# A windowed-attention network on 8 cores: the band is added by VectorE, the row maximum subtracted by GpSimd, and all four queues are put in another order

## The chip, the cores and the metric

The kernel runs on the 8 cores of one Trainium2 chip. Each core computes its own stretch of tokens, with no exchange. The metric is the device time of the slowest core in microseconds, median over runs. Each core has TensorE (PE, matmuls into PSUM), VectorE (DVE), ScalarE (ACT), GpSimd (POOL, which works on SBUF alone here) and SyncE (SP, which issues the DMAs).

## The reference

A linear-attention layer with norms comes first. Then a six-layer transformer follows (width 128, 16 heads of 64, windows of 32 tokens), whose attention is:

```python
q = l2norm(q) * qs
k = l2norm(k) * ksc
q = q * cos * scale + rotate_half(q) * sin * scale
k = k * cos * inv + rotate_half(k) * sin * inv
...
mask = (it < jb) | (it > jb + w) | (jb == -1)
sim = jnp.einsum('bhwie,bhwje->bhwij', bq, bk2) * QK_SCALE
sim = jnp.where(mask, -jnp.finfo(sim.dtype).max, sim)
attn = jax.nn.softmax(sim, -1)
out = jnp.einsum('bhwij,bhwje->bhwie', attn, bv2)
...
for i in range(DEPTH):
    x = attn_layer(shift_tokens(x), Wqkv[i], q_scale[i], k_scale[i], Wo[i]) + x
    x = ffn_layer(shift_tokens(x), ln_g[i], ln_b[i], W1[i], b1[i], W2[i], b2[i]) + x
```

The feed-forward layer is a layer norm, a gated product with an exact gelu, and a second product. Each query sees its own window of 32 keys and the one before, 64 scores in all, of which the mask (the band) leaves 33.

## The kernel before

A core computes one halo block and then three blocks of 128 tokens in each of six layers, 19 blocks (BLOCKS). The function `layers` runs a software pipeline over them: in step m of 21, block m is projected (keys, queries, values), block m-1 goes through its attention, and block m-2 through output projection and feed-forward. Inside a step each engine has a fixed queue, written out by hand as a list of calls per engine. Engines wait for each other by counting semaphores. Steps 3 to 18 hold all three parts.

Most work is done in halves of 512 columns (8 heads). Three PSUM tiles of two banks each (`tile`) rotate over nine uses, by the table `USES`: name, lag in steps, tile number. `wait_free` makes the first writer of a use wait for the readers of the use before it on that tile.

The names that matter:

- `project` (L785): keys, queries, values. `square` (L995, ScalarE) squares a half of keys or queries; `fold` (L1383, GpSimd) and `norm_square` (L1179, VectorE) add the squares up; `clamp` (L1200, VectorE, a 128x32 SBUF operation), `log_squares` and `find_roots` (L1072 and L1080, ScalarE) and `polish` (L1204, L1206, L1209, VectorE) make of them the reciprocal roots.
- `turn_cos` (L1162), `turn_sin` (L1174), `add` (L1372, GpSimd), `scale` (L1390, GpSimd): the rotation, and the scaling by the root.
- `turn_k`, `turn_q` (L795): transposes on TensorE. `copy_k` (L983, ScalarE), `copy_k2` (L1187, VectorE), `copy_q` (L1020): their moves to SBUF.
- `score` (L833 and L839): a band matmul of 128x512 (the identity times the mask in bf16), on which the products of queries and keys are accumulated.
- `largest` (L1234) and `take_max` (L1242), both on VectorE and both from PSUM; `exp` (L1014, ScalarE); `turn_probs` (L795), `copy_probs` (L1027), `attend` (L854), `sums` and `invert` (L1251 and L1257, the row sum and its reciprocal), `weigh` (L1264, VectorE), `turn_attn` (L795), `copy_attn` (L1034), `out_project` (L874).
- Feed-forward: `residual1` (L1271), `stage2` (L1042 and L1043), `ff_center` (L880), `ff_square` (L1052 and L1053), `ff_var` (L886), `ff_log` and `ff_find_root` (L1084 and L1091), `ff_polish`, `spread_rstd` (L891), `ff_norm` (L1278), `ff_affine` (L1060), `ff_up` (L903), `ff_gelu` (L1099), `ff_gate` (L1286), `ff_down` (L915). ScalarE loads the gelu table behind the root (L1064) and the exponential table behind the gelus (L1068).

The third `ff_up` writes the PSUM bank from which the first one's result is read, and so waits for the first gate:

```python
if t == 2:
    pe.wait_ge(S["gated"], 3 * f + 1)
```

The cosine product of a half is made only when that half has been squared:

```python
dve.wait_ge(S["tabled"], n + 1)
dve.wait_ge(S[f"{use}_squared"], 2 * n + half + 1)
```

Of the kernel before, what the change touches and what calls it, by code (L numbers as in the profile page):

```python
# [139 lines left out]
class Kept:  # L140
# [3 lines left out]
    def __init__(self, nc, ctx):  # L144
# [7 lines left out]
        self.ident16 = sb("ident16", [P, P], BF16)  # L152
        self.window16 = sb("window16", [P, 3, 2 * WIN], BF16)
# [47 lines left out]
def linear_attention(nc, x_in, wqv_in, lin_w_in, square_in, weights, kept, x1, x0T, xT, square, center_w, eps):  # L201
# [8 lines left out]
    with ExitStack() as ctx:  # L210
# [156 lines left out]
        def _(act):  # L367
# [77 lines left out]
            act.wait_ge(weights.tables_loaded, 16 * weights.TABLES)  # L445
            act.activation(kept.ident16[:, :], ident, ACT.Copy)
            act.activation(kept.window16[:, :, :], weights.window[:, :, :], ACT.Copy)
# [160 lines left out]
def layers(nc, weights, kept, x0T, xT, ident, mean_w, center_w, eps):  # L608

    with ExitStack() as ctx:  # L610
# [6 lines left out]
        def psum(name, cols):  # L617
# [4 lines left out]
        mid, kT, vtok, vwin, ident16, window16 = (  # L622
            kept.mid, kept.kT, kept.vtok, kept.vwin, kept.ident16, kept.window16)
# [40 lines left out]
            "maxed max_taken summed inverted weighted residual1 hatted gated x_ready "  # L664
# [32 lines left out]
        def parity_loads(layer, each):  # L697
# [4 lines left out]
        USES = (("k", 0, 1), ("kT", 1, 0), ("qT", 1, 2), ("q", 0, 0), ("scores", 1, 1),  # L702
                ("v", 0, 2), ("pT", 1, 1), ("attn", 1, 0), ("attnT", 1, 2))
# [3 lines left out]
                   "scores": (("max_taken", 2),), "pT": (("pT_copied", 2),), "attn": (("weighted", 2),),  # L707
# [69 lines left out]
        def _(pe):  # L777
# [41 lines left out]
            def score(n, half):  # L819
# [8 lines left out]
                if n == HALO:  # L828
# [90 lines left out]
            for m in range(STEPS):  # L919
                if has(m):  # L920
                    project(m, 1, "k", 0)
                if has(m - 2):
                    turn_attn(m - 2, 1)
                if has(m - 1):
                    turn_k(m - 1, 0)
                    turn_k(m - 1, 1)
                if has(m - 2):
                    out_project(m - 2)
                if has(m):
                    project(m, 1, "k", 1)  # L930
                if has(m - 1):
                    turn_q(m - 1, 0)
                if feeds(m - 2):
                    ff_center(m - 2)
                if has(m):
                    project(m, 0, "q", 0)
                if feeds(m - 2):
                    ff_var(m - 2)
                if has(m):
                    project(m, 0, "q", 1)  # L940
                if has(m - 1):
                    turn_q(m - 1, 1)
                if feeds(m - 2):
                    spread_rstd(m - 2)
                if has(m - 1):
                    score(m - 1, 0)
# [3 lines left out]
                if has(m - 1):  # L950
                    score(m - 1, 1)
                if feeds(m - 2):
# [6 lines left out]
                if has(m - 1):  # L959
# [4 lines left out]
                    turn_attn(m - 1, 0)  # L964

        @block.scalar
        def _(act):
# [17 lines left out]

            def carry_halo(half):

                act.activation(kT[0:DH, pairs_of(half), 0, 0:WIN], k_turned(0, 0, half)[:, :, P - WIN:P], ACT.Copy)\
                   .then_inc(S["halo_carried"], 1)
# [113 lines left out]
            for m in range(STEPS):  # L1103
                if has(m):
                    stage(m)
                if has(m - 2):
                    copy_attn(m - 2, 0)
                if has(m):
                    square(m, 1, "k", 0)
                if has(m - 2):  # L1110
                    copy_attn(m - 2, 1)
                if has(m - 1):
                    copy_k(m - 1, 0)
                    copy_k(m - 1, 1)
                if m == 1:
                    carry_halo(0)
                    carry_halo(1)
                if feeds(m - 2):
                    stage2(m - 2)
# [418 lines left out]
```

## Time and profile before

| what | value |
|---|---|
| median of 3 runs | 447.06 us (447.0 to 447.84) |
| the profiled execution | 447.06 us, span of its slowest core 445.3 us |
| spans of the 8 cores | 442.2 to 445.3 us |
| TensorE matmul busy | 389.2 us, 87% of the span |
| VectorE busy | 327.9 us, 74% |
| ScalarE busy | 302.5 us, 68% |
| GpSimd busy | 289.9 us, 65% |
| granted TensorE clock, mean of the core | 0.954 (1.0 in the steady steps) |

Busy shares are averages over start, steady steps and drain. Matmuls are pipelined and their ends are modelled, so the start of the next row says more than the end of one. The steady steps, from about 100 to 395 us, are where nearly all of the time goes.

### The profile page before, as it was taken

Reading aid. Unit: us, or ns where it says so; the run is one execution under the profiler, and the core shown is the slowest. Engines: PE = TensorE matmul, PEld = TensorE weight load, DVE = VectorE, ACT = ScalarE, POOL = GpSimd, SP = SyncE. Lnnn points to the kernel's source line nnn. Section 1 sums busy time; section 2 is a strip of 40 time slices with the busy share of each in tenths; the row PEclk is TensorE's granted clock in tenths of the full one; section 3 lists DMA queues with packets and bytes.
Section 4 is the critical chain, followed back from the end, with each engine's and each line's share of the span. In section 5 each row is a group of like instructions: output and inputs, shape, how many; then the busy total and the mean of one; then the engine's idle time right before and its main releaser. Section 6 shows DMA issues by size and latency. Waiting matters only on the chain. (4 is left out here: it accounts for less than half of the span.)

```text
span 445.3 us, 11463 instructions; the slowest of 8 cores (442.2 to 445.3 us)
## 1 busy us (share of the span) xinstructions
PE 389.2 (87%) x4118; PEld 275.5 (62%) x4118; DVE 327.9 (74%) x786; ACT 302.5 (68%) x686; POOL 289.9 (65%) x281
## 2 busy tenths in 40 slices
PE   1782689999999999999999999999999999998764
PEld 0441246667776767667776766777676667767543
DVE  4675578969778786977878796787879687785522
ACT  4436356477776777877678777777777777776634
POOL 9574698876676767567676656767666776765001
PEclk9885769999999999999999999999999999999986
DMA  5991041240735414462326434073440404123000
GB/s 95 245 308 48 0 96 40 58 96 2 155 107 120 107 38 95 144 143 66 80 49 189 97 97 96 13 199 81 115 110 10 97 9 90 37 60 78 21 0 18
DMA packets 94061, 39.06 MB, mean 88 GB/s; under 512 B 82104, under 2 KB 92086, under 8 KB 93238
## 3 DMA queue, kind: packets, MB, share of 16 engines
q1 hardware_dynamic: 93574, 37.82, 35.2%
q10 hardware_dynamic: 432, 0.52, 0.9%
q8 instruction: 33, 0.54, 0.5%
q14 instruction: 22, 0.18, 0.1%
HBM read 18.21 MB, written 0.20 MB: 41 GB/s over the span
## 5 line engine op out<-in xcount | busy, mean ns | idle before, releaser
L785 PE MATMUL tile<-wqkv,xs 128*128 128x512 f32 x228 | 117.9, 619 | 6.3 <-issue 4.6
L1383 POOL TENSOR_TENSOR squares<-squares 128x512 f32<-128x512 f32 x76 | 76.1, 1003 | 65.9 <-ACT squares L995 62.9
L1390 POOL TENSOR_TENSOR rot<-rot,root 128x512 f32<-128x512 f32 x76 | 77.7, 1043 | 39.7 <-DVE root L1209 39.5
L1372 POOL TENSOR_TENSOR rot<-rot,rot_sin 128x512 f32<-128x512 f32 x76 | 95.0, 1272 | 0.0
L1162 DVE TENSOR_TENSOR rot<-tile,table 128x512 f32<-128x512 f32 x76 | 52.5, 691 | 19.8 <-issue 12.0
L1174 DVE TENSOR_TENSOR rot_sin<-tile,table 128x256 f32<-128x256 f32 x152 | 56.7, 414 | 0.0
L995 ACT ACTIVATE squares<-tile 128x512 f32<-128x512 f32 x76 | 45.1, 593 | 16.1 <-PE tile L785 15.5
L1187 DVE COPY kT<-tile 64x512 f32<-64x512 f32 x38 | 26.3, 694 | 33.4 <-PE tile L795 32.9
L785 PEld LDWEIGHTS tile<-wqkv,xs 128*128 128x128 f32 x228 | 37.7, 197 | 21.0 <-issue 18.9
L795 PEld LDWEIGHTS tile<-square,rot 128*128 128x128 f32 x304 | 36.9, 144 | 21.2 <-issue 21.0
L795 PE MATMUL tile<-square,probs 128*128 128x128 f32 x304 | 44.5, 278 | 5.8 <-DVE probs L1264 1.8
L795 PEld LDWEIGHTS tile<-square,probs 128*128 128x128 f32 x304 | 33.2, 141 | 25.3 <-issue 11.4
L854 PE MATMUL tile<-vwin,pT 128*32 128x128 f32 x1216 | 39.1, 281 | 6.1 <-ACT pT L1027 5.9
L795 PE MATMUL tile<-square,rot 128*128 128x128 f32 x304 | 43.7, 277 | 0.0
L839 PE MATMUL tile<-kT,qT 128*32 128x128 f32 x1216 | 41.1, 276 | 0.0
L854 PEld LDWEIGHTS tile<-vwin,pT 128*32 128x32 f32 x1216 | 34.0, 113 | 10.6 <-issue 9.6
L874 PE MATMUL pm_a<-attnT,wo 128*128 128x128 f32 x304 | 38.5, 280 | 0.7 <-issue 0.7
L839 PEld LDWEIGHTS tile<-kT,qT 128*32 128x32 f32 x1216 | 30.9, 109 | 11.9 <-issue 11.9
L874 PEld LDWEIGHTS pm_a<-attnT,wo 128*128 128x128 f32 x304 | 35.4, 191 | 4.0 <-issue 3.8
L1099 ACT ACTIVATE gate<-pm_a,b 128x128 f32<-128x128 f32 (+1 forms) x36 | 13.2, 366 | 28.7 <-PE pm_a L903 27.4
L1034 ACT ACTIVATE attnT<-tile 128x512 f32<-128x512 f32 x38 | 22.6, 596 | 14.8 <-PE tile L795 14.8
L1264 DVE TENSOR_TENSOR probs<-tile,rinv 128x512 f32<-128x512 f32 x38 | 26.0, 691 | 5.5 <-PE tile L854 5.1
(134 smaller groups left out, 677.3 us busy)
## 6 DMA issues: line engine op xcount, KB each, us to landing
vwin<-vtok SPq DMA_DIRECT2D x114, 128.0 KB, 3.0
wqkv<-in_wqkv SPq DMA_DIRECT2D x6, 1536.0 KB, 8.7
vwin<-vtok SPq DMA_DIRECT2D x76, 64.0 KB, 2.2
wo<-in_wo SPq DMA_DIRECT2D x6, 512.0 KB, 5.2
w<-in_w SPq DMA_DIRECT2D x6, 341.0 KB, 3.1
scales<-in_scales SPq DMA_DIRECT2D x1, 768.0 KB
w<-in_w SPq DMA_DIRECT2D x12, 64.0 KB
x<-in_x SPq DMA_DIRECT2D x4, 128.0 KB, 5.8
```

The source lines that it names most:

```text
L785: pe.matmul(dst[:, c * 512:(c + 1) * 512], xs1[:, n % 2, :], wqkv[:, layer % 2, k * INNER + c * 512:k * INNER + (c + 1) * 512], start=True ...
L795: last = pe.transpose(dst[:, f * P:(f + 1) * P], src[:, f * P:(f + 1) * P], ident)
L839: last = pe.matmul(pair[rows, :, :], qT[:, u, f, rows], kT[:, f, :, before(n, w):before(n, w) + 2 * WIN], start=False, stop=True, skip_gro ...
L854: last = pe.matmul(dst[rows, 2 * f * DH:2 * (f + 1) * DH], pT[:, u, f, rows], vwin[:, u, w, f, :, :], start=True, stop=True)
L874: last = pe.matmul(p_wo, wo[:, layer % 2, f, :], attnT[:, f, :], start=(f == 0), stop=(f == FT - 1))
L995: act.activation(squares[:, k, c * 512:(c + 1) * 512], tile(use, n)[:, c * 512:(c + 1) * 512], ACT.Square).then_inc(S[f"{use}_squared"], 1)
L1162: dve.tensor_tensor(rot[:, n % 2, k, heads_of(half), :, :].rearrange("p h a d -> p h (a d)"), tile(use, n)[:, bank(half)].rearrange("p (h ...
L1174: dve.tensor_tensor(rot_sin[:, k, heads_of(half), a, :], v[:, :, 1 - a, :], bcast(sin, 1, HEADS // 2), ALU.mult).then_inc(S[f"{use}_turned ...
L1187: dve.tensor_copy(kT[DH:P, pairs_of(half), 1, keys_at(n):keys_at(n) + P], k_turned(n, 1, half))\
L1372: pool.tensor_tensor(r, r, rot_sin[:, k, heads_of(half), :, :].rearrange("p h a d -> p (h a d)"), ALU.add)\
L1383: pool.tensor_tensor(kept_part, kept_part, added_part, ALU.add).then_inc(S[f"{use}_folded"], 1)
L1390: pool.tensor_tensor(r, r, bcast(root[:, n % 2, heads], 2, DH), ALU.mult)\
```

## The change

`score` loses the band matmul, and with it go the two bf16 tensors that ScalarE filled ahead of the loop. A new function `add_band` on VectorE adds the fp32 mask to the scores as it moves them from PSUM to the SBUF tensor `probs`. `largest` then reads `probs`, and `take_max` moves to GpSimd, in place on `probs`. The tile of the scores is free after `add_band`. The table `USES` and the lists of calls on TensorE, ScalarE, VectorE and GpSimd are written in another order.

```diff
-        USES = (("k", 0, 1), ("kT", 1, 0), ("qT", 1, 2), ("q", 0, 0), ("scores", 1, 1),
-                ("v", 0, 2), ("pT", 1, 1), ("attn", 1, 0), ("attnT", 1, 2))
+        USES = (("attnT", 2, 2), ("k", 0, 1), ("kT", 1, 2), ("q", 0, 0), ("qT", 1, 1), ("scores", 1, 2), ("v", 0, 1), ("pT", 1, 2), ("attn", 1, 0))
...
-                m = window16[:, 0 if n == HALO else 2 if place_of(n) <= 0 else 1, :]
-                pe.matmul(dst[:, 512 * half:512 * (half + 1)], ident16[:, :], bcast(m, 1, FT), start=True, stop=False,
-                          skip_group_check=True)
...
-                                         start=False, stop=True, skip_group_check=True)
+                                         start=True, stop=True)
...
+            def add_band(n, half):
+
                 dve.wait_ge(S["scores_done"], 2 * n + half + 1)
                 if n >= 2:
-                    dve.wait_ge(S["max_taken"], 2 * (n - 2) + half + 1)
...
                     dve.wait_ge(S["aT_done"], 2 * (n - 2) + half + 1)
+                m = window[:, 0 if n == HALO else 2 if place_of(n) <= 0 else 1, :]
                 dve.tensor_tensor(probs[:, n % 2, heads_of(half), :],
                                   tile("scores", n)[:, bank(half)].rearrange("p (h k) -> p h k", k=2 * WIN),
-                                  bcast(rowmax[:, n % 2, heads_of(half)], 2, 2 * WIN), ALU.subtract)\
-                   .then_inc(S["max_taken"], 1)
+                                  bcast(m, 1, HEADS // 2), ALU.add).then_inc(S["banded"], 1)
+
+            def largest(n, half):
+                dve.wait_ge(S["banded"], 2 * n + half + 1)
+                if n >= 2:
+                    dve.wait_ge(S["max_taken"], 2 * (n - 2) + half + 1)
+                dve.tensor_reduce(rowmax[:, n % 2, heads_of(half)], probs[:, n % 2, heads_of(half), :],
+                                  AX.X, ALU.max).then_inc(S["maxed"], 1)
...
+            def take_max(n, half):
+                pool.wait_ge(S["maxed"], 2 * n + half + 1)
+                p = probs[:, n % 2, heads_of(half), :]
+                pool.tensor_tensor(p, p, bcast(rowmax[:, n % 2, heads_of(half)], 2, 2 * WIN), ALU.subtract)\
+                    .then_inc(S["max_taken"], 1)
```

GpSimd's list in a step is now: three `add`, `tables`, four `scale`, two `fold`, two `take_max`, one `add`. On ScalarE the second `copy_probs` of a block stands behind the `stage` of the next step, and `copy_v`, `log_squares` and `find_roots` behind it.

TensorE's queue from the last query transposes of a step to the value projection, before (tile is the rotating PSUM tile, pm_a and pm_b the feed-forward ones, xn the normed input of `ff_up`):

```order
L795 MATMUL tile<-square,rot 128x128 x4
L891 MATMUL pm_b<-square,ff_root 128x128
L833 MATMUL tile<-window,ident 128x512
L839 MATMUL tile<-kT,qT 32x128 x16
L903 MATMUL pm_a<-xn,w 128x128 x2
L903 MATMUL pm_b<-xn,w 128x128 x2
L833 MATMUL tile<-window,ident 128x512
L839 MATMUL tile<-kT,qT 32x128 x16
L903 MATMUL pm_a<-xn,w 85x128 x2
L785 MATMUL tile<-wqkv,xs 128x512 x2
```

and now:

```order
L789 MATMUL tile<-square,rot 128x128 x4
L779 MATMUL tile<-wqkv,xs 128x512
L830 MATMUL tile<-kT,qT 32x128 x16
L882 MATMUL pm_b<-square,ff_root 128x128
L830 MATMUL tile<-kT,qT 32x128 x16
L894 MATMUL pm_a<-xn,w 128x128 x2
L894 MATMUL pm_b<-xn,w 128x128 x2
L894 MATMUL pm_a<-xn,w 85x128 x2
L779 MATMUL tile<-wqkv,xs 128x512 x2
L906 MATMUL pm_b<-hid,w 128x128 x3
```

The two band matmuls are gone, and the second score block, which stood between the second and the third `ff_up`, stands ahead of the first.

VectorE's queue from the end of the maxima of a step to the weighting of the attention output, before:

```order
L1242 TENSOR_TENSOR probs<-tile,rowmax 128x512
L1179 TENSOR_REDUCE ss<-squares 128x16
L1174 TENSOR_TENSOR rot_sin<-tile,table 128x8x32 x2
L1295 SCALAR_TENSOR_TENSOR xT<-pm_b,cols,mid 128x128
L1200 TENSOR_SCALAR ss_clamped<-ss 128x32
L1251 TENSOR_REDUCE rowsum<-probs 128x16
L1257 RECIPROCAL rinv<-rowsum 128x16
L1204 TENSOR_TENSOR root_step<-root 128x32
L1206 SCALAR_TENSOR_TENSOR root_step<-root_step,ss_clamped 128x32
L1209 SCALAR_TENSOR_TENSOR root<-root_step,root 128x32
L1264 TENSOR_TENSOR probs<-tile,rinv 128x512 x2
```

and now:

```order
L1269 SCALAR_TENSOR_TENSOR hid<-pm_a,b,gate 85x128
L1163 TENSOR_REDUCE ss<-squares 128x16
L1158 TENSOR_TENSOR rot_sin<-tile,table 128x8x32 x2
L1278 SCALAR_TENSOR_TENSOR xT<-pm_b,cols,mid 128x128
L1234 TENSOR_REDUCE rowsum<-probs 128x16
L1163 TENSOR_REDUCE ss<-squares 128x16
L1183 TENSOR_SCALAR ss_clamped<-ss 128x32
L1240 RECIPROCAL rinv<-rowsum 128x16
L1247 TENSOR_TENSOR probs<-tile,rinv 128x512 x2
L1187 TENSOR_TENSOR root_step<-root 128x32
L1189 SCALAR_TENSOR_TENSOR root_step<-root_step,ss_clamped 128x32
L1192 SCALAR_TENSOR_TENSOR root<-root_step,root 128x32
```

The clamp (ss_clamped) and the second sum of squares stood ahead of, and now stand behind, the row sum, and the reciprocal and the weighting follow the clamp. The polish (root_step, root) comes after the weighting now.

ScalarE's queue behind the staging of the feed-forward input, to the first gelu, before:

```order
L995 ACTIVATE squares<-tile 128x512
L1052 ACTIVATE xcsq<-pm_a 128x128
L1053 ACTIVATE xc<-pm_a 128x128
L1020 ACTIVATE qT<-tile 128x512
L995 ACTIVATE squares<-tile 128x512
L1084 ACTIVATE var_log<-variance 128x1
L1091 ACTIVATE ff_root<-var_log 128x1
L1064 ACT_TABLE_LOAD
L1060 ACTIVATE xn<-xhat,cols 128x128
L995 ACTIVATE squares<-tile 128x512
L1020 ACTIVATE qT<-tile 128x512
L1099 ACTIVATE gate<-pm_a,b 128x128
```

and now:

```order
L984 ACTIVATE squares<-tile 128x512
L1041 ACTIVATE xcsq<-pm_a 128x128
L1042 ACTIVATE xc<-pm_a 128x128
L974 ACTIVATE kT<-tile 64x4x128
L1009 ACTIVATE qT<-tile 128x512
L1073 ACTIVATE var_log<-variance 128x1
L1009 ACTIVATE qT<-tile 128x512
L1080 ACTIVATE ff_root<-var_log 128x1
L1053 ACT_TABLE_LOAD
L984 ACTIVATE squares<-tile 128x512
L1049 ACTIVATE xn<-xhat,cols 128x128
L1088 ACTIVATE gate<-pm_a,b 128x128
```

Before, the two key copies came ahead of the staging, and the last square and the last query copy behind xn, the affine. Now the key copies are behind the staging (the first of them is the row just ahead of those shown), and the last square and both query copies ahead of the affine.

## Rows read from the trace of the kernel before

**Rows 1.** Timeline of TensorE, first and last step marker: start us, us, instruction.
```profile
100.59 0.38 PE L833 MATMUL tile<-window,ident 128*128 128x512 bf16 x1
...
394.66 0.38 PE L833 MATMUL tile<-window,ident 128*128 128x512 bf16 x1
```

**Rows 2.** Timeline of TensorE, one step; idle time and releaser in brackets.
```profile
241.40 0.67 PE L903 MATMUL pm_a<-xn,w 128*85 128x128 f32 x4
...
243.62 0.83 PE L915 MATMUL pm_b<-hid,w 128*128 128x128 f32 x6
244.56 1.08 PE L795 MATMUL tile<-square,probs 128*128 128x128 f32 x8
245.97 1.95 PE L854 MATMUL tile<-vwin,pT 128*32 128x128 f32 x64 [0.33 <-ACT pT L1027]
248.00 0.63 PE L795 MATMUL tile<-square,probs 128*128 128x128 f32 x4
...
250.77 2.02 PE L874 MATMUL pm_a<-attnT,wo 128*128 128x128 f32 x16
...
257.02 0.49 PE L891 MATMUL pm_b<-square,ff_root 128*128 128x128 f32 x2 [0.31 <-DVE ff_root L1209]
257.34 0.38 PE L833 MATMUL tile<-window,ident 128*128 128x512 bf16 x1
257.65 1.08 PE L839 MATMUL tile<-kT,qT 128*32 128x128 f32 x32
258.66 0.71 PE L903 MATMUL pm_a<-xn,w 128*128 128x128 f32 x4
```

**Rows 3.** Groups by line: count | busy us, mean ns | idle before, releaser.
```profile
L1162 DVE TENSOR_TENSOR rot<-tile,table 128x512 f32<-128x512 f32 x76 | 52.5, 691 | 19.8 <-issue 12.0 <-ACT squares L995 5.4
...
L1234 DVE TENSOR_REDUCE rowmax<-tile 128x8 f32<-128x512 f32 x38 | 25.9, 682 | 1.1 <-PE tile L839 1.0
L1242 DVE TENSOR_TENSOR probs<-tile,rowmax 128x512 f32<-128x512 f32 x38 | 25.8, 680 | 0.1
...
L1390 POOL TENSOR_TENSOR rot<-rot,root 128x512 f32<-128x512 f32 x76 | 77.7, 1043 | 39.7 <-DVE root L1209 39.5
```

**Rows 4.** Timeline of ScalarE, the same step.
```profile
242.10 0.36 ACT L1099 ACTIVATE gate<-pm_a,b 85x128 f32<-85x128 f32 x1 [1.46 <-PE pm_a L903]
242.49 1.28 ACT L1068 ACT_TABLE_LOAD   x1
243.78 1.15 ACT L1014 ACTIVATE probs<-probs 128x512 f32<-128x512 f32 x2
...
253.16 0.31 ACT L1042 ACTIVATE xs<-mid 64x128 f32<-64x128 f32 x1 [1.53 <-DVE mid L1271]
...
257.87 0.49 ACT L1060 ACTIVATE xn<-xhat,cols 128x128 f32<-128x128 f32 x1 [0.22 <-DVE xhat L1278]
```

**Rows 5.** Timeline of GpSimd, its adds in the first and in a steady step.
```profile
53.68 3.71 POOL L1372 TENSOR_TENSOR rot<-rot,rot_sin 128x512 f32<-128x512 f32 x3
...
241.38 3.74 POOL L1372 TENSOR_TENSOR rot<-rot,rot_sin 128x512 f32<-128x512 f32 x3
```

**Rows 6.** Timeline of VectorE in the same two stretches.
```profile
54.75 0.23 DVE L1200 TENSOR_SCALAR ss_clamped<-ss 128x32 f32<-128x32 f32 x1
55.54 0.67 DVE L1204 TENSOR_TENSOR root_step<-root 128x32 f32<-128x32 f32 x1 [0.56 <-ACT root L1080]
56.24 1.19 DVE L1206 SCALAR_TENSOR_TENSOR root_step<-root_step,ss_clamped 128x32 f32<-128x32 f32 x1
...
240.81 0.68 DVE L1242 TENSOR_TENSOR probs<-tile,rowmax 128x512 f32<-128x512 f32 x1
241.41 0.34 DVE L1286 SCALAR_TENSOR_TENSOR hid<-pm_b,b,gate 128x128 f32<-128x128 f32 x1
...
244.76 0.40 DVE L1200 TENSOR_SCALAR ss_clamped<-ss 128x32 f32<-128x32 f32 x1
245.08 1.20 DVE L1251 TENSOR_REDUCE rowsum<-probs 128x16 f32<-128x1024 f32 x1
```

More of the change, by code:

```diff
@@ L919, in _ @@
             for m in range(STEPS):
+                if has(m - 2):
+                    turn_attn(m - 2, 0)
                 if has(m):
@@ L923, in _ @@
                     turn_attn(m - 2, 1)
+                if has(m):
+                    project(m, 1, "k", 1)
+                if has(m - 2):
+                    out_project(m - 2)
                 if has(m - 1):
                     turn_k(m - 1, 0)
[L926 to L934, printed above, removed]
                 if has(m):
@@ L937, in _ @@
                 if feeds(m - 2):
+                    ff_center(m - 2)
+                if has(m - 1):
+                    turn_k(m - 1, 1)
+                    turn_q(m - 1, 0)
+                if feeds(m - 2):
                     ff_var(m - 2)
+                if has(m - 1):
+                    turn_q(m - 1, 1)
                 if has(m):
@@ L941, in _ @@
                 if has(m - 1):
-                    turn_q(m - 1, 1)
+                    score(m - 1, 0)
                 if feeds(m - 2):
@@ L945, in _ @@
                 if has(m - 1):
-                    score(m - 1, 0)
+                    score(m - 1, 1)
                 if feeds(m - 2):
@@ L949, in _ @@
                     ff_up(m - 2, 1)
-                if has(m - 1):
-                    score(m - 1, 1)
-                if feeds(m - 2):
                     ff_up(m - 2, 2)
@@ L1106, in _ @@
                 if has(m - 2):
+                    copy_probs(m - 2, 1)
+                if has(m - 1):
+                    copy_v(m - 1, 0)
+                    copy_v(m - 1, 1)
+                    log_squares(m - 1)
+                    find_roots(m - 1)
+                if has(m - 2):
                     copy_attn(m - 2, 0)
+                    copy_attn(m - 2, 1)
                 if has(m):
                     square(m, 1, "k", 0)
-                if has(m - 2):
-                    copy_attn(m - 2, 1)
+                    square(m, 1, "k", 1)
+                if feeds(m - 2):
+                    stage2(m - 2)
                 if has(m - 1):
                     copy_k(m - 1, 0)
[L1114 to L1119, printed above, removed]
                 if has(m):
-                    square(m, 1, "k", 1)
+                    square(m, 0, "q", 0)
                 if feeds(m - 2):
@@ L1124, in _ @@
                 if has(m - 1):
+                    copy_k(m - 1, 1)
                     copy_q(m - 1, 0)
-                if has(m):
-                    square(m, 0, "q", 0)
                 if feeds(m - 2):
                     ff_log(m - 2)
-                    ff_find_root(m - 2)
-                    load_gelu()
-                    ff_affine(m - 2)
-                if has(m):
-                    square(m, 0, "q", 1)
                 if has(m - 1):
@@ L1137, in _ @@
                 if feeds(m - 2):
+                    ff_find_root(m - 2)
+                    load_gelu()
+                if has(m):
+                    square(m, 0, "q", 1)
+                if feeds(m - 2):
+                    ff_affine(m - 2)
                     ff_gelu(m - 2, 0)
@@ L1300, in _ @@
             for m in range(STEPS):
[L1301 to L1303 removed]
                 if has(m - 1):
[L1305 removed]
+                    polish(m - 1)
                 if has(m):
                     turn_cos(m, 1, "k", 0)
[L1308 to L1312 removed]
+                    turn_sin(m, 1, "k", 0)
                 if has(m - 2):
@@ L1315, in _ @@
                 if has(m):
-                    turn_sin(m, 1, "k", 0)
                     turn_cos(m, 1, "k", 1)
+                    turn_sin(m, 1, "k", 1)
+                if has(m - 1):
+                    copy_k2(m - 1, 0)
+                    copy_k2(m - 1, 1)
                 if feeds(m - 2):
@@ L1350, in _ @@
                     residual2(m - 2)
+                if has(m - 1):
+                    sums(m - 1)
                 if has(m):
+                    norm_square(m, 0, "q")
                     clamp(m)
                 if has(m - 1):
-                    sums(m - 1)
                     invert(m - 1)
-                if has(m):
-                    polish(m)
+                    weigh(m - 1, 0)
+                    weigh(m - 1, 1)
         @block.gpsimd
```

93 lines of the change are left out of this document (31 added, 62 removed).

## Prediction

> **What bounds the kernel now.** I read the groups of instructions first, then the timeline of TensorE over one step, then the other three engines over the same step. Between the first score marker shown, at 100.59, and the last, at 394.66, lie 15 steps of the loop, so one step takes 294.07 / 15 = 19.60 us [rows 1]. In a step TensorE is nearly always busy. The reader is to see in [rows 2] how little it waits: 0.11 us before the probability transposes at 244.56 (the block ahead ends at 244.45), 0.33 before 245.97, 0.08 before 248.00, 0.31 before 257.02. Blocks that follow without a wait overlap by about 0.15 (the row at 257.02 ends at 257.51, the next starts at 257.34), so each wait costs about that much more: 0.83 + 4 x 0.14 = 1.4 us. TensorE's own work is thus about 18.2 us of 19.6, and the kernel is bound by TensorE with small hand-over gaps. The other engines have more room: ScalarE waits 1.46 us for the third piece of the feed-forward tile alone [rows 4].
>
> But the step is also a ring of hand-overs, since ScalarE's and VectorE's programs are fixed queues. So the question is not only what TensorE loses in work, but which ring closes last in the new order.
>
> **What the change removes.** Two band matmuls per step. From 257.34 to the start of the score block at 257.65 is 0.31 us [rows 2], two of them 0.62 us, 19 blocks 11.8 us. Their own duration reads 0.38, but the next block starts before it ends, so 0.31 counts. TensorE's work per step falls to about 17.5 us. If nothing else changed, that would be 447.06 - 11.8 = 435 us.
>
> **What it adds and moves between engines.** VectorE read the scores twice from PSUM (682 and 680 ns). Now it adds the band (one PSUM and one SBUF operand, the form of the cosine product, 691 ns) and takes the maximum from SBUF. No row shows a maximum of 512 columns from SBUF; a sum of 1024 columns from SBUF takes 1.20 us [rows 6], so half of it is 0.6 and the PSUM form is 0.68 [rows 3]. I take 0.68. VectorE's load is unchanged. GpSimd gets two subtractions per step with the row maximum spread over 64 columns, which is the form of its scaling by the root: 1.04 us [rows 3]. The bound above is its add of two full tensors, 3.71 / 3 = 1.24 us [rows 5]. It has room for 2.1 us more per step.
>
> **The new ring, step by step.** I set 0 at the start of the first feed-forward matmul block. Hand-overs cost what rows show: 0.04 to ScalarE or VectorE, about 0.15 from either to TensorE (exp ends 244.40, transposes start 244.56) [rows 2, 4].
>
> Leg 1, to the exponentials. The third feed-forward block waits until VectorE has read the first one's tile. Before, a score block stood between them; now it follows at once. The first block takes 0.71, gelu 0.37, the gate 0.35, so the third block starts at 1.66 with hand-overs, where TensorE was free at 1.0: a new wait of 0.6 us. It ends at 2.33 (0.67, 241.40 [rows 2]), its gelu starts at 2.37, the table load 0.39 later, the exponentials 1.29 after that, at 4.05, and the second ends 1.15 later, at 5.20 [rows 4].
>
> Leg 2, to the first transpose of the attention output. VectorE sums from 5.24; the next operation can start 1.13 later, at 6.37. The sum of squares takes 0.41, and the clamp, which waits for it, could start at 6.83. **Here is the step on which I rest the sign.** The clamp takes 0.23 us at 54.75 and ends at 54.98. GpSimd's three adds there start at 53.68 and take 3.71, so the first ends at about 54.92. The polish that follows takes 0.67 at 55.54 (ends 56.21; second add ends 56.16) and 1.19 at 56.24 (ends 57.43; third add ends 57.39) [rows 5, 6]. Both work on 32 columns, as the clamp does, and their length has nothing to do with their size. At 244.76 the clamp ends at 245.16, GpSimd's adds at 245.12. Each time the VectorE operation ends 0.04 to 0.06 us after a GpSimd operation does. So these small operations wait for GpSimd's current instruction and slip in between two of them.
>
> The Trainium skill, SBUF — State Buffer, section on the two sides of SBUF, says the same: VectorE and GpSimd share one port pair as an exclusive lock, for which VectorE operations with two SBUF inputs or in a two-port mode compete, and whoever starts second waits for the whole instruction. By that rule the clamp and the polish are caught, and the sums and maxima are not.
>
> In the old order the clamp met the last of three adds near its end. In the new one GpSimd runs two subtractions and then four adds in a row. VectorE's operations overlap by 0.08 (240.81 + 0.68 ends after 241.41 [rows 6]), so from the first gate at 1.16 the band addition, the second gate and the second maximum follow at 1.41, 2.01 and 2.27, and the maximum is ready at 2.95; the second subtraction starts at 3.09, 0.14 behind it, and gives way to the adds 1.00 later, at 4.09; these change over at 5.33, 6.57 and 7.82. The clamp, ready at 6.83, is held to 7.86 instead of ending at 7.0. The reciprocal stands behind it, then the weighting (0.69), and TensorE's transpose waits for that: it starts at 8.9. Without the hold it would start at 8.28, when the second attention product ends: that product starts at 7.35, since it waits for a copy of the probabilities that ScalarE now makes after staging the next block. So the hold costs 0.62 us a step. The polish can be caught too, but it is needed 1.5 us later than it ends, so that one is hidden behind the wait for the squares; uncovered it would cost up to 1.2.
>
> The Trainium skill, GPSIMD Engine Reference, section 4.1 Engine selection, has elementwise work with two inputs about twice as slow on GpSimd as on VectorE. The rows have 1.04 against 0.68, a factor of 1.5. By the factor two a subtraction takes 1.36, the changeover comes at 6.9, just behind the clamp's start, and the hold nearly vanishes: that is the second rival.
>
> Leg 3, back to the feed-forward block. From 8.9 TensorE runs transpose, projection, transpose, projection, then the output projection at 11.63 (it waits 0.1 for a copy). That one takes 2.02, VectorE's residual is done at 13.98, and staging starts at 14.02. Before, ScalarE needed 4.71 us from staging at 253.16 to the affine at 257.87 [rows 4], with one staging, two squares, the centred pair, one query copy, logarithm, root and table load. Now two key copies and a second query copy stand in it too. Start to start in that timeline staging costs 0.65, a copy or square 0.48 to 0.55, the centred pair 0.33, logarithm and root 0.47, the table 1.29, the affine 0.49; with three copies of keys or queries more the stretch is 5.73 without a pause. The last square and the second query copy stood behind the affine before and stand ahead of it now, about 1 us of that stretch. The affine ends at 20.24, the next feed-forward block starts at 20.4.
>
> **The sum.** The step becomes 20.39 instead of 19.60: TensorE's 17.5 of work and 2.9 of waits. 15 x 0.79 = 11.8 us. The step into the first full one and the drain have no more than one hold each and the longer way of the scores over a third engine: I take 0.8 together. Ahead of the loop ScalarE loses two small casts that I count as nothing, since it waits there. The profiled execution took 447.06 us (span 445.3), which is also the median, so 447.06 + 12.6 = 459.7; I say 459.5.
>
> **Rivals.**
> Second: no hold, because the clamp is ready 0.3 us earlier or GpSimd changes over 0.3 later than I reckon. Then the step is 19.77, + 0.17, and the time 447.06 + 2.5 + 0.8 = 450. For it speaks that the margin is 0.26 us after some twelve links; against it that the instants rest on the same rows.
> Third, faster: ScalarE's stretch between residual and affine doesn't close the ring, since its copies overlap or start before I think. TensorE then stays the bound, with waits of at most 1.4 us as now plus 0.2 for the maximum: 17.5 + 1.6 = 19.1, and the time is 447.06 - 15 x 0.5 = 439.5. It decides for a gain as soon as all waits of TensorE in a step stay under 2.1 us. For it speaks that ScalarE is busy for only 68% of the span (the table above); against, that leg 3 has no idle time in it.
> Fourth, much slower: polish or the feed-forward polish is caught as well, 1.2 us more per step, 459.5 + 18 = 477.
>
> **How the numbers follow.** Forecast (hold and ScalarE's ring) 0.50, its own range 454 to 465. No hold 0.21, from 446.5 to 453. Faster 0.23. Much slower 0.06. 0.2% is about what a measurement of this kernel tells from no change; of the no-hold case 0.04 lie within it and 0.02 below. So faster 0.25, same 0.04, slower 0.71. The range goes from 442 to 465: it leaves out most of the third case and the fourth, about 2 in 10.
>
> **What would show it.** After the change: step markers 20.4 us apart. The clamp lasts 0.8 to 1.1 us and ends just after an add on GpSimd. TensorE waits about 0.6 us before the third feed-forward block and 0.6 before the first attention transpose, for the probabilities that VectorE weighted. ScalarE has no pause between staging and affine. If the clamp lasts 0.2, the hold is wrong and the time is near 450. If TensorE has waits under 2.1 us a step, ScalarE's ring is wrong and the kernel is faster.

## The result and the profile after

The changed kernel takes 454.76 us (median of 4 runs, 454.52 to 454.89), and the kernel before 447.45 us on the same chip (4 runs, 447.0 to 448.48). The ratio is 1.016, 95% interval 1.0139 to 1.018: 1.6% slower. The forecast was 459.5 us, so its sign and its range held, and its size was 4.7 us too high. The profiled execution took 454.67 us (span 452.9). Some executions run some per cent longer, with a lower granted clock on one die, and the times below are medians of the others, unless a range is given.

The page of the kernel after, the busy shares and the group of the subtraction: count | busy us, mean ns | idle before, releaser.

```profile
PE 385.9 (85%) x4080; PEld 271.5 (60%) x4080; DVE 341.6 (75%) x786; ACT 302.6 (67%) x684; POOL 328.1 (72%) x319
...
L1372 POOL TENSOR_TENSOR probs<-probs,rowmax 128x512 f32<-128x512 f32 x38 | 39.6, 1042 | 13.9 <-DVE rowmax L1227 13.7
```

The same view by lines, for VectorE.

```profile
L1219 DVE TENSOR_TENSOR probs<-tile,window 128x512 f32<-128x512 f32 x38 | 25.9, 683 | 0.9 <-PE tile L830 0.9
L1227 DVE TENSOR_REDUCE rowmax<-probs 128x8 f32<-128x512 f32 x38 | 25.9, 682 | 0.7
L1183 DVE TENSOR_SCALAR ss_clamped<-ss 128x32 f32<-128x32 f32 x19 | 18.6, 979 | 0.7
```

Band addition, maximum and subtraction cost about what was forecast from [rows 3] (683, 682 and 1042 ns). VectorE is busier by 13.7 us all the same, and 10.5 us of that is the 19 clamps, whose mean rose from 428 to 979 ns. Their work is the same, so this is time in which VectorE stands still and is counted as busy.

One step on TensorE after the change, from the first feed-forward block to the next score block; it answers to [rows 2].

```profile
242.32 0.71 PE L894 MATMUL pm_a<-xn,w 128*128 128x128 f32 x4
242.87 0.61 PE L894 MATMUL pm_b<-xn,w 128*128 128x128 f32 x4
243.88 0.67 PE L894 MATMUL pm_a<-xn,w 128*85 128x128 f32 x4 [0.40 <-DVE hid L1269]
...
248.45 2.13 PE L845 MATMUL tile<-vwin,pT 128*32 128x128 f32 x64 [0.32 <-ACT pT L1016]
251.17 0.63 PE L789 MATMUL tile<-square,probs 128*128 128x128 f32 x4 [0.60 <-DVE probs L1247]
...
260.00 1.08 PE L830 MATMUL tile<-kT,qT 128*32 128x128 f32 x32
```

The score block at 260.00 stood at 239.88 one step earlier, 20.12 us; the median of the steady steps is 20.11 (before 19.60). The two waits that the forecast named are there: 0.40 us for the first gate ahead of the third `ff_up`, and 0.60 us for the weighted probabilities ahead of the transpose. VectorE and GpSimd in the same stretch show the second one's cause; these rows answer to [rows 5] and [rows 6].

```profile
247.45 1.22 DVE L1234 TENSOR_REDUCE rowsum<-probs 128x16 f32<-128x1024 f32 x1
248.59 0.41 DVE L1163 TENSOR_REDUCE ss<-squares 128x16 f32<-128x256 f32 x1
249.03 1.11 DVE L1183 TENSOR_SCALAR ss_clamped<-ss 128x32 f32<-128x32 f32 x1
250.06 0.24 DVE L1240 RECIPROCAL rinv<-rowsum 128x16 f32<-128x16 f32 x1
250.34 1.29 DVE L1247 TENSOR_TENSOR probs<-tile,rinv 128x512 f32<-128x512 f32 x2
```
```profile
246.35 4.98 POOL L1348 TENSOR_TENSOR rot<-rot,rot_sin 128x512 f32<-128x512 f32 x4
```

Four adds in 4.98 us are 1.245 each, so the third ends at 246.35 + 3.74 = 250.09. The clamp, ready at 249.03, ends at 250.14, 0.05 later.

Where the 7.6 us between the profiled executions lie: the first full step begins at 99.09 instead of 100.59 (-1.5); 15 steps at 0.51 more give 7.7; and the last two of them take 1.7 us longer on this core (core 7, the slowest) than 20.11 each; behind them 0.3 comes back. That 1.7 is TensorE's clock. One window of core 7 and of core 2, whose span is 449.6 us, shows it (us, busy per engine, then the granted clock, DMA share, GB/s).

```profile
380.00:400.00 20.00, 19.44 (x206) 13.97 (x206) 14.58 (x38) 13.83 (x30) 14.72 (x14) 0.86 0.20 43
```
```profile
380.00:400.00 20.00, 18.52 (x213) 13.31 (x212) 16.31 (x38) 14.77 (x33) 15.66 (x15) 1.00 0.26 54
```

On core 2 the 15 steps go from 99.00 to 400.53, 20.10 each; on core 7 from 99.09 to 402.52. Both run the same program. From 380 to 400 core 7 gets through 206 matmuls and core 2 through 213, core 7 at a mean clock of 0.86, between the two levels of 1.2 and 2.4 GHz. The steady step is therefore the quantity that tells the causes apart below; the total also carries such differences.

### The profile page after: what moved, and what is told of

The parts are those of the page before. It is cut to its first block and busy times, and to the rows that moved or that the text cites. A ratio compares the mean times of both kernels' runs of the same rounds, so it can differ in the third digit from the quotient of the medians.

```text
span 452.9 us, 11422 instructions; the slowest of 8 cores (449.6 to 452.9 us)
## 1 busy us (share of the span) xinstructions
PE 385.9 (85%) x4080; PEld 271.5 (60%) x4080; DVE 341.6 (75%) x786; ACT 302.6 (67%) x684; POOL 328.1 (72%) x319
## 5 line engine op out<-in xcount | busy, mean ns | idle before, releaser
L1366 POOL TENSOR_TENSOR rot<-rot,root 128x512 f32<-128x512 f32 x76 | 76.8, 1042 | 11.6 <-DVE root L1192 11.6
L1372 POOL TENSOR_TENSOR probs<-probs,rowmax 128x512 f32<-128x512 f32 x38 | 39.6, 1042 | 13.9 <-DVE rowmax L1227 13.7
L984 ACT ACTIVATE squares<-tile 128x512 f32<-128x512 f32 x76 | 43.2, 595 | 6.4 <-PE tile L779 6.2
L845 PE MATMUL tile<-vwin,pT 128*32 128x128 f32 x1216 | 40.8, 279 | 5.2 <-ACT pT L1016 5.2
L845 PEld LDWEIGHTS tile<-vwin,pT 128*32 128x32 f32 x1216 | 32.4, 111 | 12.9 <-issue 9.2
L894 PE MATMUL pm_a<-xn,w 128*128 128x128 f32 (+1 forms) x144 | 26.2, 307 | 7.6 <-DVE hid L1269 6.7
```

The lines of the kernel that those rows point to most:

```text
L845: last = pe.matmul(dst[rows, 2 * f * DH:2 * (f + 1) * DH], pT[:, u, f, rows], vwin[:, u, w, f, :, :], start=True, stop=True)
L984: act.activation(squares[:, k, c * 512:(c + 1) * 512], tile(use, n)[:, c * 512:(c + 1) * 512], ACT.Square).then_inc(S[f"{use}_squared"], 1)
L1366: pool.tensor_tensor(r, r, bcast(root[:, n % 2, heads], 2, DH), ALU.mult)\
L1372: pool.tensor_tensor(p, p, bcast(rowmax[:, n % 2, heads_of(half)], 2, 2 * WIN), ALU.subtract)\
```

## The experiments

The theory: the hold of the clamp, that is, the time for which it waits for GpSimd's running add, costs about 0.6 us per step, and the new order with it is what makes the kernel slower. The rivals: something else of the new order (the later copies, the chain over a third engine), or the new operations by themselves.

**1. The clamp in a form that is not held.** The sums of squares get a second column that holds 1e-24, and the clamp is the maximum over the two columns. The values are the same.

```diff
-                dve.tensor_scalar(ss_clamped[:, :], ss[:, :], 1e-24, None, ALU.max).then_inc(S["clamped"], 1)
+                dve.tensor_reduce(ss_clamped[:, :], ss[:, :, :], AX.X, ALU.max).then_inc(S["clamped"], 1)
...
+            pool.memset(ss[:, :, 1], 1e-24)
```

> The changed kernel with one operation in another form: the sums of squares get a second column that holds 1e-24, and the clamp is a maximum over the two columns (a reduction with one SBUF input, like the sums and maxima, which keep their length beside a busy GpSimd) instead of a maximum with a constant. Same values. My theory, that the clamp waits for the end of GpSimd's current add and the reciprocal, the weighting and TensorE wait behind it: the clamp falls from 1.11 us to about 0.2, the weighting is then bound by the attention product, the first attention transpose starts 0.65 us earlier, the step goes from 20.11 to about 19.45 us and the time from 454.8 to about 445. Rival, that the hold is there but another wait ends last at the same place (ScalarE's copies, the attention product): less than 0.2 us a step, 452 to 455.

Measured: 445.34 us, ratio to before 0.9945 (0.9931 to 0.996). The step is 19.46 us (the score block at 238.73 stood at 219.27 a step earlier). VectorE of this kernel, and TensorE's transpose, in one step:

```profile
246.45 0.22 DVE L1183 TENSOR_REDUCE ss_clamped<-ss 128x32 f32<-128x64 f32 x1
246.58 0.24 DVE L1240 RECIPROCAL rinv<-rowsum 128x16 f32<-128x16 f32 x1
247.06 0.69 DVE L1247 TENSOR_TENSOR probs<-tile,rinv 128x512 f32<-128x512 f32 x1 [0.23 <-DVE rinv L1240]
```
```profile
245.86 2.12 PE L845 MATMUL tile<-vwin,pT 128*32 128x128 f32 x64 [0.32 <-ACT pT L1016]
247.92 0.66 PE L789 MATMUL tile<-square,probs 128*128 128x128 f32 x4
```
```profile
243.77 4.99 POOL L1348 TENSOR_TENSOR rot<-rot,rot_sin 128x512 f32<-128x512 f32 x4
```

GpSimd is in the middle of its adds (243.77 to 248.76) as before, the clamp takes 0.22 instead of 1.11 us, and the wait ahead of the transpose is gone. The hold is worth 20.11 - 19.46 = 0.65 us a step, 9.4 us in all: more than the whole loss of 7.3 us. This one line turns the change from 1.6% slower to 0.5% faster. The Trainium skill, SBUF — State Buffer, section Who interferes with whom, says that a reduction never contends with GpSimd on this chip, while an operation with a constant operand can; the clamp's 0.22 against 1.11 us agrees with it.

**2. The copy of the second half of the probabilities put back ahead of the staging of the next block.** The held clamp stays.

```diff
-                if has(m - 2):
-                    copy_probs(m - 2, 1)
...
                     copy_probs(m - 1, 0)
+                    copy_probs(m - 1, 1)
```

> The changed kernel with ScalarE's second copy of the probabilities ahead of the staging of the next block, as it stood in the kernel before, instead of behind it. The second attention product starts about 0.2 us earlier. My theory has the weighting wait for the held clamp and not for that product, so nothing is gained: 454 to 455.5. Rival, that the late copy is on the ring: 0.2 to 0.6 us a step, 446 to 452.

Measured: 454.98 us (454.82 to 455.1), ratio 1.016 (1.0145 to 1.0175). The later copy costs nothing while the clamp is held.

**3. Both edits together.**

> The two edits together (clamp as a reduction, both copies of the probabilities ahead of the staging). Without the hold the second attention product is what the first transpose waits for, so the earlier copy counts now: 0.65 + 0.2 us a step, about 442. Rival, that the copy is off the ring in either case: the same as the free clamp alone.

Measured: 444.49 us, ratio 0.9923 (0.9908 to 0.9938); the step is 19.41. The step shrank by 0.05 where 0.2 was expected, and the total missed the expected 442. TensorE's attention product (both halves in one row) and VectorE behind it:

```profile
245.77 1.95 PE L845 MATMUL tile<-vwin,pT 128*32 128x128 f32 x64 [0.32 <-ACT pT L1016]
```
```profile
246.49 0.24 DVE L1239 RECIPROCAL rinv<-rowsum 128x16 f32<-128x16 f32 x1
246.96 0.69 DVE L1246 TENSOR_TENSOR probs<-tile,rinv 128x512 f32<-128x512 f32 x1 [0.23 <-DVE rinv L1239]
247.84 0.69 DVE L1246 TENSOR_TENSOR probs<-tile,rinv 128x512 f32<-128x512 f32 x1 [0.18 <-PE tile L845]
```

The reciprocal is done at 246.73, but the weighting starts only at 246.96, 1.19 us behind the start of the product. In experiment 1 it is 1.20 (247.06 against 245.86) and before it is 1.19 (247.16 against the 245.97 of [rows 2]), so without the hold the weighting goes by the first half of that product. Counted from the first feed-forward block, the product starts at 6.12 with the copy late (245.86 - 239.74) and early (245.77 - 239.65). Only its second half comes earlier, and that is all that this copy can gain.

**4. The new order with the old operations.** The band on TensorE and both maximum operations on VectorE, with the new table and lists; the cut is against the kernel before.

```diff
-        USES = (("k", 0, 1), ("kT", 1, 0), ("qT", 1, 2), ("q", 0, 0), ("scores", 1, 1),
-                ("v", 0, 2), ("pT", 1, 1), ("attn", 1, 0), ("attnT", 1, 2))
+        USES = (("attnT", 2, 2), ("k", 0, 1), ("kT", 1, 2), ("q", 0, 0), ("qT", 1, 1), ("scores", 1, 2), ("v", 0, 1), ("pT", 1, 2), ("attn", 1, 0))
...
```

> The new order of all queues and the new PSUM table, but the operations of before: band matmul on TensorE, maximum and subtraction on VectorE from PSUM, no subtraction on GpSimd. Two more matmul blocks of 0.31 us stand in the score part, which TensorE itself bounds there. GpSimd has 2 us less, but its third add waits for the last sine product, so the clamp still meets an add and is held, about 0.4 us less long. My theory: 20.11 + 0.6 - 0.4 = 20.3 us a step, about 458. Rival, that the operations (third engine on the path of the scores, GpSimd's load) cost and the order gains: at or below the kernel before, 440 to 447.

Measured: 456.8 us, ratio 1.021 (1.0189 to 1.0231). So the new order is slower than the old one without the new operations too. In this kernel GpSimd's adds run in two pairs, the second of them behind the sine products, and the clamp meets the last add:

```profile
252.15 2.51 POOL L1356 TENSOR_TENSOR rot<-rot,rot_sin 128x512 f32<-128x512 f32 x2 [1.16 <-DVE rot_sin L1166]
```
```profile
253.98 0.72 DVE L1191 TENSOR_SCALAR ss_clamped<-ss 128x32 f32<-128x32 f32 x1
```
```profile
255.72 0.63 PE L794 MATMUL tile<-square,probs 128*128 128x128 f32 x4 [0.21 <-DVE probs L1255]
```

The adds end at 254.66 and the clamp at 254.70. The step is 20.13 us (a score block at 226.13 and 246.26), nearly as long as with the new operations: these take two band matmuls off TensorE, and the longer hold takes that back (TensorE waits 0.21 us here and 0.60 in the kernel after). The 2 us more in the total lie ahead of the steady steps: the first full one begins at 103.36 here and at 99.09 in the kernel after. What this order would take with the free clamp was not run.

**5. The old order with the new operations.** The old table and lists; the two subtractions stand behind the second `fold` on GpSimd. The cut is against the kernel after.

```diff
-        USES = (("attnT", 2, 2), ("k", 0, 1), ("kT", 1, 2), ("q", 0, 0), ("qT", 1, 1), ("scores", 1, 2), ("v", 0, 1), ("pT", 1, 2), ("attn", 1, 0))
+        USES = (("k", 0, 1), ("kT", 1, 0), ("qT", 1, 2), ("q", 0, 0), ("scores", 1, 1),
+                ("v", 0, 2), ("pT", 1, 1), ("attn", 1, 0), ("attnT", 1, 2))
...
```

> The order of all queues and the PSUM table of before, but the new operations: no band matmul, band added and maximum taken on VectorE where maximum and subtraction stood, and the two subtractions on GpSimd right behind the second fold. My theory: GpSimd's three adds now run 3 us later than before, from about 2.8 us behind the first maximum, and in the old order the polish stands ahead of the weighting. So clamp and polish are both held by the adds on the path: the weighting of the attention output starts 1.5 to 2 us later than at 247.16 in the step shown of before, TensorE saves 0.6. About 20.7 to 21.2 us a step, 463 to 473. Rival, that the new order is what costs and the operations gain what TensorE no longer does: 436 to 440.

Measured: 473.47 us, ratio 1.0557 (1.0518 to 1.0595), half a microsecond above the expected range; the step, 20.87 (the transpose below was at 240.55 a step earlier), lies within it. VectorE, GpSimd and TensorE:

```profile
256.50 1.22 DVE L1192 TENSOR_SCALAR ss_clamped<-ss 128x32 f32<-128x32 f32 x1
...
258.95 0.25 DVE L1249 RECIPROCAL rinv<-rowsum 128x16 f32<-128x16 f32 x1
259.12 1.09 DVE L1196 TENSOR_TENSOR root_step<-root 128x32 f32<-128x32 f32 x1
```
```profile
256.42 3.75 POOL L1364 TENSOR_TENSOR rot<-rot,rot_sin 128x512 f32<-128x512 f32 x3
```
```profile
261.42 0.63 PE L790 MATMUL tile<-square,probs 128*128 128x128 f32 x4 [1.55 <-DVE probs L1256]
```

The subtractions push the adds later, and now clamp and polish are both caught ahead of the weighting. The clamp ends at 257.72 and the first add at 257.67; the polish's first operation ends at 260.21, the adds at 260.17. TensorE waits 1.55 us. The short steps at the start grow too: the first two go from 65.32 to 103.71 here, against 65.25 to 100.59. So the two halves of the change don't add up: alone, the new order makes the kernel 2.1% slower and the new operations 5.6%, and both together 1.6%. The new order takes the polish's hold off the path and leaves the clamp's on it.

**6. The free clamp in the kernel before.** The same edit as in experiment 1.

> The kernel before with the clamp as a reduction over two columns, as in free_clamp. In it the clamp lasts 0.40 us and ends with GpSimd's last add. My theory: it falls to 0.2, the row sum and all behind it come 0.2 earlier, of which TensorE can use 0.15 (the first attention transpose waits 0.08 visibly for the weighting and 0.14 for the refill): 444.5 to 446. Rival, that the attention product bounds the weighting: no change, 447 to 448.

Measured: 447.31 us (12 runs), ratio 0.999 (0.9972 to 1.0007). That the hold cost the kernel before something was wrong.

```profile
243.91 0.21 DVE L1200 TENSOR_REDUCE ss_clamped<-ss 128x32 f32<-128x64 f32 x1
246.30 0.69 DVE L1264 TENSOR_TENSOR probs<-tile,rinv 128x512 f32<-128x512 f32 x1
```
```profile
245.11 1.96 PE L854 MATMUL tile<-vwin,pT 128*32 128x128 f32 x64 [0.32 <-ACT pT L1027]
```

The clamp is shorter (0.21 instead of 0.40 us), and the weighting starts 1.19 us behind the start of the attention product, exactly as before. It waits for that product with either clamp, and the hold lay inside this wait. So the gain of experiment 1 is no general gain of that form: it is the hold that the new order had put on the path.

**7. The clamp twice.** A second clamp, into a tensor that nobody reads, ahead of the real one.

```diff
+                dve.tensor_scalar(again[:, :], ss[:, :], 1e-24, None, ALU.max)
```

> The changed kernel with the clamp done twice in a row, the first time into a scratch column that nobody reads. My theory, that such an operation gets in only when GpSimd changes from one instruction to the next: the first ends as now with the third add, the second ends 0.04 us behind the fourth, 1.24 us later. The step grows from 20.11 to 21.3 us, the time to 472 to 476. Rival, that a clamp beside a busy GpSimd is slow by itself (1.1 us each): the second ends 1.1 us later but at no changeover; or that it is held once only: + 0.15 us a step, 457.

> The same kernel as two_clamps, whose times lay 20 us apart while its trace had a step of 21.3 us: the clamp done twice in a row, the first time into a scratch column. Theory as before: each of the two ends with an add on GpSimd, 1.24 us a step more than the changed kernel, 472 to 476. Rival: what made that run long belongs to the kernel, and it stays above 480.

In the second of these runs the transpose stood at 241.49 and 262.80 on core 4, a step of 21.31 us, as expected:

```profile
262.80 0.63 PE L790 MATMUL tile<-square,probs 128*128 128x128 f32 x4 [1.82 <-DVE probs L1249]
```
```profile
259.44 1.11 DVE L1184 TENSOR_SCALAR again<-ss 128x32 f32<-128x32 f32 x1
260.46 1.31 DVE L1185 TENSOR_SCALAR ss_clamped<-ss 128x32 f32<-128x32 f32 x1
```
```profile
256.76 4.97 POOL L1350 TENSOR_TENSOR rot<-rot,rot_sin 128x512 f32<-128x512 f32 x4
```

The third add ends at 260.49 and the first clamp at 260.55; the fourth ends at 261.73 and the second clamp at 261.77. Two clamps take two changeovers of GpSimd. A clamp that is slow by itself beside a busy GpSimd would not end with the adds, so that rival is out. The totals are above the expectation: 484.29 to 504.17 us (3 executions), then 488.59 to 492.02 (4 executions). In the profiled one of the four, core 4 has a span of 473.8 us and core 2 one of 487.7. The same window on core 2 and on core 4:

```profile
105.00:190.00 85.00, 77.84 (x807) 57.50 (x807) 62.51 (x144) 55.23 (x115) 57.62 (x55) 0.81 0.30 73
```
```profile
105.00:190.00 85.00, 74.46 (x848) 53.22 (x848) 68.89 (x156) 59.18 (x129) 62.36 (x61) 1.00 0.39 101
```

Core 2 was granted 0.81 there and did 807 matmuls where core 4 did 848. The span of core 4 fits the expected 472 to 476 us; what the slower cores have above it goes with this clock. Why it falls in this kernel was not settled.

**8. The first half of the value projection between the second and the third `ff_up`.** On top of experiment 3; the idea is to fill the wait for the first gate with work.

```diff
                     ff_up(m - 2, 1)
-                    ff_up(m - 2, 2)
                 if has(m):
                     project(m, 0, "v", 0)
+                if feeds(m - 2):
+                    ff_up(m - 2, 2)
```

> The kernel both (free clamp, both copies early) with the first value projection (0.86 us) between the second and the third feed-forward block. TensorE now waits 0.4 us visibly, 0.54 in all, for the first gate ahead of that third block; the projection fills it and makes the third block 0.3 us later. Theory, that the path runs through third block, gelu, table load and exponentials (TensorE waits again before the attention product): 0.3 us a step slower, 448 to 450. Rival, that TensorE's work is the bound again: 0.5 us a step faster, 436 to 438.

Measured: 447.59 us, ratio 0.9993 (0.9971 to 1.0016), and the step 19.64 instead of 19.41: 0.23 us where 0.3 was expected. The wait at the third `ff_up` is filled, and one ahead of the transposes of the probabilities takes its place:

```profile
225.83 1.09 PE L789 MATMUL tile<-square,probs 128*128 128x128 f32 x8 [0.60 <-ACT probs L1005]
```

The exponentials begin 4.17 us behind the first feed-forward block here (225.05 - 220.88) and 3.94 behind it in experiment 3 (243.59 - 239.65). That is the same 0.23: the path runs through the third `ff_up` and ScalarE, as the theory had it.

**9. The feed-forward part in the order of before.** On top of experiment 3: `spread_rstd` ahead of both score blocks and the second score block between the second and third `ff_up` on TensorE; the affine ahead of the second query copy and the last square on ScalarE; the feed-forward polish ahead of the last sine products on VectorE.

```diff
-                if has(m - 1):
-                    score(m - 1, 0)
...
                     spread_rstd(m - 2)
-                    score(m - 1, 1)
+                    score(m - 1, 0)
...
+                if has(m - 1):
+                    score(m - 1, 1)
+                if feeds(m - 2):
                     ff_up(m - 2, 2)
```

> The kernel both, with the feed-forward part of the step put back into the order of before: the spread of the root ahead of the first score block and the second score block between the second and third feed-forward block on TensorE, the affine ahead of the second query copy and the last square on ScalarE, the feed-forward polish between cosine and sine product on VectorE. Theory: what the new order still costs without the hold is the uncovered wait for the first gate and the affine behind square and copy. The first feed-forward block can start 0.6 us earlier, the third 0.2 us earlier, and the ring closes through the third: 19.4 - 0.2 = 19.2 us a step, 441 to 443. Rival, that this part is even: 444 to 445.5.

Measured: 441.99 us (441.52 to 442.87), ratio 0.9879 (0.9853 to 0.9904): 1.2% faster than before and the fastest of all. TensorE in one step of this kernel:

```profile
236.20 0.49 PE L882 MATMUL pm_b<-square,ff_root 128*128 128x128 f32 x2 [0.28 <-DVE ff_root L1191]
236.62 1.08 PE L830 MATMUL tile<-kT,qT 128*32 128x128 f32 x32
237.63 0.71 PE L894 MATMUL pm_a<-xn,w 128*128 128x128 f32 x4
238.18 0.61 PE L894 MATMUL pm_b<-xn,w 128*128 128x128 f32 x4
238.72 1.08 PE L830 MATMUL tile<-kT,qT 128*32 128x128 f32 x32
239.73 0.67 PE L894 MATMUL pm_a<-xn,w 128*85 128x128 f32 x4
...
255.91 1.08 PE L830 MATMUL tile<-kT,qT 128*32 128x128 f32 x32
```

The step is 255.91 - 236.62 = 19.29 us, and the wait at the third `ff_up` is gone.

| kernel | step, us | time, us |
|---|---|---|
| before | 19.60 | 447.45 |
| old order, new operations (5) | 20.87 | 473.47 |
| new order, old operations (4) | 20.13 | 456.8 |
| the change | 20.11 | 454.76 |
| the change, free clamp (1) | 19.46 | 445.34 |
| free clamp and copies first (3) | 19.41 | 444.49 |
| the same, feed-forward as before (9) | 19.29 | 441.99 |

An estimate from this table: the two band matmuls cost 0.42 us a step (worked out below), so without the hold, and if the order cost nothing else, the change would stand at 19.60 - 0.42 = 19.18. Experiment 1 stands at 19.46. So the new order costs some 0.28 us a step beside the hold; experiments 3 and 9 take back 0.05 and 0.12 of it, and the rest is not accounted for.

## Why the prediction was right in its sign and off in its size

**The hold, right.** With 0 at the first feed-forward block (242.32), the clamp could start at 6.71 (forecast 6.83), ends at 7.82 (7.86), and the transpose starts at 8.85 (8.9). Forecast cost 0.62 us a step, measured by experiment 1 as 0.65. The second rival, no hold, fell; its time of 450 assumed more cost elsewhere than experiment 1 shows (445.34).

**Leg 1, right.** The third `ff_up` starts at 1.56 (1.66) and the second exponential ends at 5.09 (5.20).

**The polish, off the path as forecast.** Its first operation takes 0.52 us at 251.54, partly held. GpSimd's scaling waits 0.65 us for the root that it makes (to 252.66), so the forecast slack of 1.5 us is not there, but no engine on the path waits for that scaling in this step. Experiment 5 shows it uncovered: with clamp and polish both on the path TensorE waits 1.55 us.

**Leg 3, the term that was mis-sized.** "The affine ends at 20.24, the next feed-forward block starts at 20.4." It starts at 20.12 in the step shown, 20.11 in the median. ScalarE of the kernel after; the stretch answers to [rows 4]:

```profile
256.22 0.31 ACT L1031 ACTIVATE xs<-mid 64x128 f32<-64x128 f32 x1 [1.51 <-DVE mid L1254]
...
261.36 0.60 ACT L984 ACTIVATE squares<-tile 128x512 f32<-128x512 f32 x1
261.86 0.50 ACT L1049 ACTIVATE xn<-xhat,cols 128x128 f32<-128x128 f32 x1
```

Staging starts at 13.90 instead of 14.02, which is 0.12; the stretch from there to the affine is 5.64 instead of 5.73, 0.09; and from the affine's start to the matmul 0.58 pass instead of 0.64, 0.06. Together 0.27 us, 15 times that is 4.1 of the 4.7 us. The rest is 1.5 us less in the start-up and 1.7 us more by the clock, where 0.8 together had been allowed; that these two nearly cancel is luck.

That leg closed the ring by ScalarE alone was only half shown. ScalarE has no pause in it, as forecast; but from 251.64 to the next feed-forward block TensorE has no named wait either, and it starts that block 1.01 us behind the score block at 261.43, the distance that it has without any wait before (257.65 to 258.66 [rows 2]). So its own queue accounts for the instant as well as ScalarE's does; the two arrive together. Experiment 9 changes both engines' lists at once and so doesn't part them.

**What the removal saves, wrong by a third.** The forecast took 0.31 us for each band matmul, from its own start to that of the score block. The rows of before and of experiment 9 have the same neighbours with and without it: from `spread_rstd` to the score block 257.02 to 257.65 = 0.63 before [rows 2], and 236.20 to 236.62 = 0.42 without; from the second `ff_up` to the next score block 259.21 to 259.96 = 0.75 before (rows below), and 238.18 to 238.72 = 0.54 without. So a band matmul cost 0.21 us, 0.42 a step, 8.0 us in all instead of 11.8. Part of the score block's own start had been hidden under it.

```profile
259.21 0.61 PE L903 MATMUL pm_b<-xn,w 128*128 128x128 f32 x4
...
259.96 1.08 PE L839 MATMUL tile<-kT,qT 128*32 128x128 f32 x32
```

This didn't move the forecast, which rested on the ring and not on TensorE's work. It does move the third rival, "17.5 of work" and "a gain as soon as all waits of TensorE in a step stay under 2.1 us". In the step shown of the kernel after the trace names 0.40 + 0.32 + 0.60 = 1.32 us of waits; counted as the prediction counts (a gap of 0.11 too, and 0.14 for each of the four) they come to about 2.0. By that sign the kernel should have been faster, and it is slower. With 0.42 in place of 0.62 TensorE's work is about 17.8 us and the bound 1.8, which has the sign right, though 17.8 + 2.0 still leaves 0.3 us of the step unexplained. In experiment 9 the trace names only 0.28 and 0.22 us of waits in a step besides gaps of about 0.1, and the step is still 19.29, not 17.5 + 1. The faster rival's 439.5 us is not reached by any kernel here.

**One-sided rivals.** The much slower one (477, a second operation caught on the path) comes near what experiment 5 has: 473.47. It needed the old order, where the polish stands ahead of the weighting.

## What to carry to other kernels

In this kernel a small VectorE operation stood on the path for nearly as long as one GpSimd instruction takes (1.11 against 1.245 us). So wherever work is given to GpSimd, look for the short VectorE operations that now fall into its back-to-back run, and see who stands behind them in the queue. Choose their form (a reduction here) or their place. Price a removed block by what lies between its neighbours with and without it, and not by its own start to the next start: its successor may have begun under its cover.

## What the hardware showed that was not expected

- The clamp on 128x32 takes 0.22 us as a reduction over 128x64, and 1.11 as an operation with a constant, beside the same GpSimd adds. It reads twice as much and is five times as fast there.
- A held VectorE operation gets in between two GpSimd instructions that follow without a pause, one for each changeover: the clamp ends 0.04 us after an add in experiment 4 and 0.05 in the kernel after; of two clamps in a row each ends 0.04 to 0.06 us after an add of its own (step 21.31 against 20.11 us). GpSimd loses hardly anything by it (four adds take 4.98 us with a held clamp and 4.99 without).
- The hold doesn't show as a wait. VectorE's row is long (mean 979 ns against 428) and counts as busy; only its length gives it away, against the 0.23 us of the shortest clamp [rows 6] and the place where it ends.
